# Four graph layers: node work of layers 2 to 4 moved from whole-array phases into the edge sweeps

### What is the reference?

```python
# N = 6250 nodes, E = 206250 edges, F = 128
h = relu(layernorm(x));  x = x + attention_layer(h, src, dst, edge_attr_10)      # layer 1
h = relu(layernorm(x))                                                            # layer 2
x = x + h @ W_self + b_self + (segment_sum(h[src], dst) / max(deg, 1)) @ W_neigh
h = relu(layernorm(x))                                                            # layer 3
f = 0.95 * segment_sum(h[src] * edge_weight, dst)
x = x + ((h + 2 * f) / 2 + 0.05 * h) @ W + b
h = relu(layernorm(x))                                                            # layer 4
m = relu(concat(h[src], h[dst], edge_attr_32) @ W1.T + b1) @ W2.T + b2
y = h + relu(segment_sum(m, dst) @ Wu.T + bu)
x = x + layernorm(y) * gamma + beta
```

### Which lines change?

In layers 1 to 3 (the second to the fourth) a window of 64 nodes is completed after every second block of edges, in the same loop: its sums are copied, multiplied by the weights, added to rows loaded from an HBM table of the residual, normalized, and the rows of the next layer's table are stored (ScalarE issues these stores). Each layer has its own gather table. The sweep over the edges visits only the 403 blocks that hold edges in these three layers, and no layer gathers the padding blocks. What remains as a phase is the end of layer 0 and the start of layer 1, where `prep(1)` now multiplies h by `W_self` and adds it to x. `W2` and `Wu` of the last layer are multiplied into one matrix at the start. The diff is cut to its core.

```diff
+        def uses(l, c, i):
+            return l * (FULL + (c < REST)) + i + 1
+        def before(i, c, lag):
+            return i + (c - lag) // BODY, (c - lag) % BODY
+        def has(i, c, lag):
+            return not isinstance(i, int) or 0 <= i * BODY + c - lag < NBR
+        def finished(i, c, lag):
+            j, e = before(i, c, lag)
+            if e % 2 == 0:
+                return None
+            k = j * SLOTS + e // 2
+            return (k, e // 2) if not isinstance(k, int) or 0 <= k < FN_FEW else None
+        def sweep(eng, one, extra, t=None, per=0):
+            for c in range(BODY):
+                one(0, c)
+            with eng.Fori(1, FULL) as i:
+                with t.loop(i, FULL - 1, per, 1) if t else nullcontext():
+                    for c in range(BODY):
+                        one(i, c)
+            for c in range(REST + extra):
+                one(FULL, c)
...
-                            return
                         eng.wait_ge(m["q"], n + 1)
-                        if l == 3:
-                            y = bk[1][0:NPT, :].rearrange("p (k f) -> p k f", k=2)
+                        if l == 1:
                             at = bass.ds(n * 2 * F, 2 * F)
-                            v.tensor_scalar(A[0:NPT, at].rearrange("p (k f) -> p k f", k=2), y[:, :, 0:F], 1.0, None, ALU.mult)
-                            v.tensor_tensor(C[0:NPT, at].rearrange("p (k f) -> p k f", k=2), y[:, :, F:],
-                                            b1[0:NPT, :].unsqueeze(1).to_broadcast([NPT, 2, F]), ALU.add).then_inc(m["qs"], 1)
+                            v.tensor_tensor(R[0:NPT, at], R[0:NPT, at], bk[1][0:NPT, 0:2 * F], ALU.add).then_inc(m["qs"], 1)
...
-                        v.tensor_tensor(A[:, at], A[:, at], bank[4 + c % 2][:, w * W:(w + 1) * W], ALU.add).then_inc(added[l], 1)
+                        v.tensor_tensor(acc[:, at], acc[:, at], bank[4 + c % 2][:, w * W:(w + 1) * W], ALU.add).then_inc(added[l], 1)
...
+                def stage(l, k, slot, base=None):
+                    m, at = fin[l], bass.ds(finish_base(eng, k, base), FW)
+                    if l == 2:
+                        v.tensor_scalar(fa[:, slot, :], R[:, at], 1.0 - ALPHA, None, ALU.mult).then_inc(m["st"], 1)
+                        return
+                    v.tensor_scalar(fa[:, slot, :], A[:, at], 1.0, None, ALU.mult)
+                    rows_ = 2 if l == 3 else 1
+                    v.tensor_scalar(fd[0:rows_, slot, :], D[0:rows_, at], 1.0, None, ALU.mult).then_inc(m["st"], 1)
...
+                def statistics(l, k, slot, x):
+                    m = fin[l]
+                    v.bn_stats(f6[:, slot, :], x).then_inc(ch, 1)
+                    when(ch, t.up(), eng, "dve")
+                    v.bn_aggr(fmv[:, slot, :], f6[:, slot, :]).then_inc(m["var"], 1)
+                def scales(l, k, slot):
+                    eng.wait_ge(fin[l]["sd"], k + 1)
+                    link(v.reciprocal(frs[:, slot:slot + 1], fsd[:, slot:slot + 1]))
+                def finish(l, k, slot):
+                    m, b = fin[l], slot % 4
+                    z = bank[(6 if l == 3 else 0) + slot % 2][0:FW, 0:F + 1]
+                    x = fx[:, b, :]
+                    eng.wait_ge(m["win"], 16 * (k + 1))
+                    if not (isinstance(k, int) and k < REUSE):
+                        eng.wait_ge(m["out"], 16 * STORES[l] * (k - REUSE + 1))
+                    eng.wait_ge(m["y"], k + 1)
+                    if l == 1:
+                        link(v.tensor_scalar(frc[:, slot:slot + 1], z[:, F:], 1.0, None, ALU.max))
+                        link(v.reciprocal(frc[:, slot:slot + 1], frc[:, slot:slot + 1]))
+                        link(v.scalar_tensor_tensor(out=x, in0=z[:, 0:F], scalar=frc[:, slot:slot + 1], in1=fin_in[:, slot, 0:F],
+                                                    op0=ALU.mult, op1=ALU.add))
+                    elif l == 2:
+                        link(v.tensor_tensor(x, z[:, 0:F], fin_in[:, slot, 0:F], ALU.add))
+                    else:
+                        link(v.scalar_tensor_tensor(out=x, in0=z[:, 0:F], scalar=0.0, in1=fin_in[:, slot, F:], op0=ALU.max, op1=ALU.add))
+                    statistics(l, k, slot, x)
...
+                    rs, mean = frs[:, slot:slot + 1], fmv[:, slot, 0:1]
+                    if l < 3:
+                        v.tensor_scalar(fnb[:, slot:slot + 1], mean, -1.0, rs, ALU.mult, ALU.mult).then_inc(m["nb"], 1)
+                        return
+                    link(v.tensor_scalar(fxh[:, b, 0:F], x, mean, rs, ALU.subtract, ALU.mult))
+                    link(v.tensor_tensor(fxh[:, b, 0:F], fxh[:, b, 0:F], g3[0:FW, :], ALU.mult))
+                    v.tensor_tensor(fxh[:, b, F:], fxh[:, b, 0:F], fin_in[:, slot, 0:F], ALU.add).then_inc(m["o"], 1)
+                def next_sums(k, slot, base=None):
+                    m, at = fin[1], bass.ds(finish_base(eng, k, base), FW)
+                    if isinstance(k, int) and k == 0:
+                        eng.wait_ge(p_stored, 32)
+                    eng.wait_ge(m["T"], k + 1)
+                    v.tensor_scalar(R[:, at], bank[2 + slot % 2][:, 0:FW], (0.5 + ALPHA) / (1.0 - ALPHA), None,
+                                    ALU.mult).then_inc(m["sums"], 1)
...
+                    def one(i, c):
                         n = i * BODY + c
-                        eng.wait_ge(mm[l], after(n - 1))
-                        if l == 1:
...
+                            eng.wait_ge(fin[l]["st"], ks[0] + 1)
+                        if has(i, c, 1):
+                            accumulate(l, *before(i, c, 1), mm[l], D if l == 1 else None, 1)
+                        if not FEW_:
...
+                        if ks := finished(i, c, 1):
+                            j, e = before(i, c, 1)
+                            eng.wait_ge(added[l], after(NW * (j * BODY + e + 1) if has(i, c, 1) else NW * NBR))
+                            stage(l, *ks)
+                        if l == 2 and (ks := finished(i, c, 4)):
+                            products(*ks)
+                        if ks := finished(i, c, 2):
+                            finish(l, *ks)
+                        if l == 1 and (ks := finished(i, c, 3)):
+                            next_sums(*ks)
+                    sweep(eng, one, 6, t, (BODY if l == 2 else 0) + (SLOTS * LINKS[l] if FEW_ else 0))
...
+                        v.tensor_tensor(ring[:, c].rearrange("p j f -> p (j f)"), ring[:, c].rearrange("p j f -> p (j f)"),
                                         bank[2 + c % 2][:, :], ALU.add).then_inc(summed, 1)
-                    if b:
-                        accumulate(3, i, c - 1, mm[3], None, 0, regs)
+                    if FEW_ and (ks := finished(i, c, 2)):
+                        eng.wait_ge(fin[3]["st"], ks[0] + 1)
+                    if has(i, c, 1):
+                        accumulate(3, *before(i, c, 1), mm[3], None, 0, regs)
+                    if not FEW_:
+                        return
+                    if ks := finished(i, c, 3):
+                        finish(3, *ks)
+                    if ks := finished(i, c, 1):
+                        j, e = before(i, c, 1)
+                        eng.wait_ge(added[3], after(NW * (j * BODY + e + 1) if has(i, c, 1) else NW * NBR))
+                        stage(3, *ks)
                 locate3(0, 0)
                 locate3(1, 1)
-                steps(eng, layer3)
-                eng.wait_ge(added[3], after(NW * NB))
...
+                    eng.wait_ge(x_loaded, 32)
+                    g.tensor_tensor(rows(U), rows(U), be0[0:NPT, :].unsqueeze(1).to_broadcast([NPT, NTL, F]), ALU.add).then_inc(with_beta, 1)
                 if l == 0:
-                    eng.wait_ge(wT_ps, 1)
-                eng.wait_ge(h_stored, 16 * GATHERABLE[l])
-                with eng.Fori(0, IT) as i:
+                    eng.wait_ge(wT_ps, 2)
+                if l < 2:
+                    eng.wait_ge(h_stored, 16 * (l + 1))
+                else:
+                    eng.wait_ge(tables_ready, l - 1)
+                def gather(i, c):
+                    p = c // PIECE
+                    if c % PIECE == 0:
+                        when(idx_ready[p], 16 * (l * IT + i + 1), eng, "pool")
+                    when(mm[l], after(i * BODY + c - BODY + 1), eng, "pool")
+                    for j in range(TB):
+                        k = (c % PIECE) * TB + j
+                        g.indirect_dma_start(
+                            out=ring[:, c, j, :], out_offset=None, in_=tables[l][:, :],
+                            in_offset=bass.IndirectOffsetOnAxis(ap=idx[:, p, k:k + 1], axis=0)).then_inc(gathered[c], 16)
+                with eng.Fori(0, FULL) as i:
                     for c in range(BODY):
-                        p = c // PIECE
-                        if c % PIECE == 0:
-                            when(idx_ready[p], 16 * (l * IT + i + 1), eng, "pool")
-
```

(224 more changed lines are left out.)

381 lines of the change are left out of this document (191 added, 190 removed), and 3 rows, old and new, of the table node.

### Where does the old version spend its time?

How to read it: one execution, slowest core, us unless ns; L and a number is a source line. 1 busy time by engine, 2 the same in 40 slices (tenths; PEclk the granted TensorE clock), 3 DMA queues, 4 the chain that set the end, 5 groups by cost and what they waited for, 6 DMA issues and landing times.

```text
span 9381.6 us, 133976 instructions
## 1 busy us (share of the span) xinstructions
PE 6006.5 (64%) x28293; PEld 5027.0 (54%) x28293; DVE 2904.8 (31%) x10882; ACT 1314.0 (14%) x4677; POOL 6203.8 (66%) x6507
## 2 busy tenths in 40 slices
PE   5577777777846666666653333333357888888884
PEld 3466666666634444444443333333345777777772
DVE  4556566665541111111151111111132222222223
ACT  0233333333100000000000000000001222222220
POOL 2477777777247777777727777777734777777771
PEclk9999999999955555555555555555555555555555
DMA  2222222222111111111111111111112222222221
GB/s 62 54 63 62 64 63 64 63 64 63 32 51 53 53 53 53 53 53 53 53 34 53 53 53 53 53 53 53 53 25 69 70 69 69 70 69 69 70 70 20
DMA packets 419193, 528.69 MB, mean 56 GB/s; under 512 B 213578, under 2 KB 301791, under 8 KB 418976
## 3 DMA queue, kind: packets, MB, share of 16 engines
q0 software_dynamic: 207872, 426.14, 16.4%
q1 hardware_dynamic: 211103, 100.63, 4.2%
HBM read 501.57 MB, written 24.58 MB: 56 GB/s over the span
## 4 chain that ended last, share of the span: by engine, by line
POOL 39%; PE 26%; issue 18%; DVE 8%; DMA 6%; SPq 1%; DVEq 1%; POOLq 1%; ACT 0%; ACTq 0%
POOL ring L825 39%; PE bank L1060 26%; DMA ring<-h_table,idx 5%; DVE U L481 1%; DVE U L479 1%; SPq L833 1%; DMA idx<-in_src_cols 1%; PE bank L1063 0%; DVE U L456 0%; DVE S L406 0%; DVE U L476 0%; DMA u_table<-CD 0%; DVE stat L346 0%; DVE stat L337 0%; POOLq L235 0%
## 5 line engine op out<-in xcount | busy, mean ns | idle before, releaser
L825 POOL DMA_INDIRECT ring<-h_table,idx x6496 | 6175.2, 951 | 2817.4 <-issue 1958.6
L1060 PE MATMUL bank<-S,ring 128*128 128x32 f32 x12992 | 3611.5, 407 | 1297.6 <-DMA ring<-h_table,idx 1283.8
L1060 PEld LDWEIGHTS bank<-S,ring 128*128 128x128 f32 x12992 | 3077.0, 320 | 1658.1 <-issue 1421.1
L1060 PE MATMUL bank<-S,CD 64*128 64x128 f32 x3248 | 840.0, 437 | 249.5 <-DMA S<-b_table 247.9
L494 DVE TENSOR_TENSOR A<-A,bank 128x32 f32 x1624 | 299.8, 185 | 2101.7 <-PE bank L1060 2096.8
L1060 PE MATMUL bank<-S,ones 128*1 128x32 f32 x3248 | 429.4, 224 | 784.4 <-DMA ring<-h_table,idx 762.5
L1060 PEld LDWEIGHTS bank<-S,CD 64*128 64x128 f32 x3248 | 722.3, 325 | 278.4 <-issue 255.9
L493 DVE TENSOR_TENSOR CD<-CD,bank 33x32 f32 (+1 forms) x812 | 141.7, 174 | 1908.7 <-PE bank L1060 1905.2
L1060 PEld LDWEIGHTS bank<-S,ones 128*1 128x1 f32 x3248 | 150.0, 80 | 905.9 <-issue 827.2
L750 DVE TENSOR_TENSOR ring<-ring,bank 128x512 f32<-128x512 f32 x406 | 279.1, 687 | 1088.5 <-DMA ring<-h_table,idx 651.9
L406 DVE TENSOR_TENSOR S<-iota,dloc 128x128 f32<-128x128 f32 (+1 forms) x1624 | 471.2, 290 | 353.4 <-PE bank L1060 287.6
(11 more groups left out here) (196 smaller groups left out, 4197.1 us busy)
## 6 DMA issues: line engine op xcount, KB each, us to landing
ring<-h_table,idx POOLq DMA_INDIRECT x6496, 2.5
CD<-in_ea_rows SPq DMA_DIRECT2D x406, 64.0 KB
U<-u_table SPq DMA_DIRECT2D x1218, 8.7 KB
h_table<-A SPq DMA_DIRECT2D x3, 3125.0 KB
U<-in_ea_cols SPq DMA_DIRECT2D x58, 154.0 KB
ea_rows<-in_ea_cols SPq DMA_DIRECT2D x58, 154.0 KB
S<-b_table SPq DMA_DIRECT2D x406, 16.0 KB
idx<-in_src_cols SPq DMA_DIRECT2D x232, 14.0 KB
```

Source lines behind the costliest of these rows:

```text
L825: g.indirect_dma_start(out=ring[:, c, j, :], out_offset=None, in_=h_table[:, :], in_offset=bass.IndirectOffsetOnAxis(ap=idx[:, p, k:k + 1] ...
L1060: return nc.tensor.matmul(to, l_, r_, start=start, stop=stop)
```

### What were the times without the change?

| quantity | value |
|---|---|
| measured time, median of 3 | 9389.11 us (9387.93 to 9389.31) |
| span of the profiled execution | 9381.6 us |
| PE busy | 6006.5 us (64%) |
| POOL busy | 6203.8 us (66%) |
| DVE busy | 2904.8 us (31%) |
| ACT busy | 1314.0 us (14%) |
| gather instructions (POOL) | 6496, 6175.2 us busy, 951 ns each |
| granted TensorE clock, mean | 0.639 of full speed |

### Did it help?

The edit saved 5.4% of the run time.

The changed kernel takes 8882.94 us (median of 4 runs, 8881.62 to 8885.99), the kernel before 9388.82 us beside it (9387.93 to 9389.31). The ratio is 0.9462, 95% interval 0.9449 to 0.9476: 506 us less. The profiled span is 8880.7 us, 500.9 us shorter.

The account below looks back on a forecast made before the run. GpSimd's gathers were taken to pace layers 1 to 3. Gaps (495 us) and padding (45 us) save 540 us; less 40 to 50, 25 and 10 us, about 460 us remain: 8930 us, between 8860 and 9070 us.

Parts of the forecast that it names:

- The drain: At the end of layers 1 to 3, 30 to 35 us of each gap stay, so about 495 of 596 us go.
- The padding: Layers 1 to 3: twelve gathers fewer per layer save 15 us in each, 45 us together; layer 0 should not gain.
- The products in the last layer: Layer 3: two more products per window add 0.52 us per block, 4.84 us of 4.97; with waits, 40 to 50 us lost.
- the feared waits through VectorE and ScalarE: Layers 1 to 3: window chain stretches blocks from 4.97 to about 5.5 us, 600 us lost, about 9450 us; slower: chance 0.05.
- The start of layer 1: Before the sums of layer 1: its heavier preparation may cost 10 us.
- The slower gathers of layers 1 and 2: Layers 1 and 2: the fuller VectorE and the extra DMAs may slow the gathers by some 25 us.

### Why was the prediction right, and which of its terms were off?

The direction and the mechanism were right: 8930 us with a range of 8860 to 9070 us was forecast, 8882.94 us measured, a gain of 506 us where 459 us were expected. Three terms erred to one side, by 36, 38 and 7 us, and one to the other, by 41 us, so the closeness of the total is in part luck. Layers are numbered from 0 here. The runs that changed one thing were measured in a second series, in which the kernel before was 0.11% faster (9378.15 us); their differences from the changed kernel are taken in proportion to it and are uncertain by some 20 us.

**The main cause.** Before, GpSimd, which issues a gather every 1.25 us and paces layers 1 to 3, stood still between the layers while whole arrays were multiplied, normalized and stored: 159.0, 224.0 and (to the end) 214.2 us. In the changed kernel these are 18.1, 23.8 and 24.2 us, 531 us less. That overlap makes the gain, and not cheaper node work, was shown by taking the 64-node windows of the last layer alone out of the sweep and completing them behind it: the kernel took 9288.2 us, 416 us more in proportion than with them inside, and the end behind the last gather grew from 24 to 450 us, twice the old phase. Inside the sweep the node work of that layer kept VectorE busy for 413 us, where the old phase took 87 us of it, yet it lengthened the layer's gathers by only 6 to 10 us. The Trainium skill, page Perfetto Trace Analysis, section Optimization Strategy, says that where the most contended engine changes over time, interleaving the regimes may improve performance; this case agrees, with 531 us of gaps gone.

**The drain, forecast 30 to 35 us for each gap.** The drain is what stays of a gap: the last gathers landing, the last sums and one window. It measured 18.1, 23.8 and 24.2 us, 66 us in sum, where the forecast's 495 us of gain left 101 us. The estimate took the landing of the last gather from the kernel before, 8.3 us, where the last tiles were padding with 128 equal rows; without them the last gathers of layers 1 and 2 landed after 3.1 and 3.9 us. With the padding put back they landed after 9.0 and 8.5 us, and the three gaps were 5 us longer in sum, so the landing explains only a part; the rest is the last sums and a window's own chain, which were sized too high.

**The padding, forecast 45 us.** With it put back the kernel was 45 us slower (interval about 25 to 65 us). In the traces 38 us of it lie in the gathers of layers 1 to 3 and 5 us in the gaps. This term holds.

**The products in the last layer, forecast 4.84 us of TensorE work per block and 40 to 50 us lost to waits.** The first number was too low and the second too high. TensorE went from 4.40 us busy per block (878 us for 199.5 blocks in 1000 us) to 5.00 us (995 us for 199 blocks), 0.60 us more where 0.52 us were forecast: the two products of a window took 0.68 us each by their own rows (135.4 us for 198), not 0.52 us; why the sum grew by 0.60 us per block and not by 0.68 us the rows do not settle. The work before was read too low as well, 4.32 us, from 161 gathers in 200 us; 798 gathers in 1000 us make a block 5.01 us long and not 4.97 us. Nearly all of the 0.61 us of idle time per block was used, and a block went from 5.01 to 5.03 us; the loss was 6 to 10 us against the kernel with the windows outside. With the products done twice the kernel was 235 us slower, 1.16 us for each of 202 windows; per block TensorE had 0.63 us more work and took 0.60 us longer, so next to nothing was hidden. So the pace of TensorE and that of GpSimd meet in this layer almost exactly, and the feared waits through VectorE and ScalarE, the way by which the forecast saw a block stretched to 5.5 us, did not appear. The Trainium skill, page Perfetto Trace Analysis, section Identifying the Most-Contended Engine, calls matmul busy time a poor measure of the distance to roofline and has TensorE's headroom judged by MFU or by the busy share of weight loads. On headroom the measurement differs: the share of weight loads was 83% in this layer and that of matmuls 99.5%, and what the doubled products cost says that TensorE had no room for more of them, as the 99.5% showed. How far the layer is from roofline was not measured.

**The start of layer 1, forecast 10 us.** This is the term that was most wrong: it cost 7.5 us up to the first gather (in one trace; four other kernels that share this start had it 1 to 7 us late) and a stall of 43.3 us behind it. The forecast took the heavier preparation of layer 1 for 10 us. By the trace it took 105 us instead of 24 us, and most of that was hidden behind GpSimd, which can run ahead of TensorE by the 14 blocks of the ring and fills them in 70 us. Before, the sums began 13 us after the first gather; now they began at 2792 us, 93 us after it, when the preparation and the clearing behind it had ended. On top of that, SyncE's queue held the next index loads behind the store of the residual table and seven residual windows. With these index loads moved ahead the kernel took 22 us less, and 26.9 us of the stall remained, now released by TensorE.

**The slower gathers of layers 1 and 2, forecast 25 us.** Against the 15 us that twelve gathers less give, layer 1 lost 52.9 us, of which 43.3 us are the stall, so 9.6 us; layer 2 lost 7.9 us. Together 17.5 us, in the range of the guess. What of this is VectorE, the extra DMAs or waits was not separated, and neither was what the separate gather tables and the merged matrix of the last layer do by themselves.

Added up: the shorter drains brought 36 us more than expected (531 against 495 us), the last layer some 38 us (7 us lost in the two traces where 40 to 50 us were feared) and the gathers 7 us, and the start of layer 1 took 41 us back. That is 40 us, against 41 us between the forecast gain of 460 us and the 501 us by which the span is shorter.

### What carries over to other kernels?

When one engine paces a loop and stands still between loops, price the change by those gaps less one drain, and check for each engine per iteration whether the moved work still fits beside the pace: here TensorE had 0.61 us of 5.01 us per block left and the windows used 0.60 us of it. A buffer ring hides a late consumer only for its own length, so work put in front of the first sums is to be priced by its own length against the ring's (here 105 us of preparation and 21 us of clearing against 70 us). A load that the pacing engine needs should not stand behind other work in the same queue. Moved work that is nearly free inside the loop can cost more than the old phase if it ends up outside it: 450 us against 214 us here, one window after another with two buffers.

### What was not expected of the hardware?

- A gather of 128 equal rows lands late: 8.0 to 9.0 us after its start at the end of a layer with padding, 3.1 to 3.9 us without it. The DMA engines were 67% to 71% busy in three stretches of 25 us at such an end and 39% to 51% in others that cut it differently, against 14% to 16% without padding. What in the memory or the queues does it was not tried.
- TensorE's busy time reached 99.5% over 1000 us (99.1% over the whole layer) with small products (128 x 32 and 64 x 128), with hardly a slower pace of the gathers: 796 of them in 1000 us, where 798 were issued while TensorE was 88% busy. In the kernel with the padding put back it was 99.9% with 799 gathers.
